# A graph network in one program: the first chunk's permutation and the second plan moved into the placing steps

### Which function is being tuned?

```python
edge_index = jnp.stack([src, dst])
# layer 0: sum of x[src] + relvectors[type] by dst, then a GRU cell
msg = h[edge_src] + relvectors[edge_rel]
red = jax.ops.segment_sum(msg, edge_dst, num_segments=h.shape[0])
gru = _gru_cell(red, h, w_ih, w_hh, b_ih, b_hh)
x = _layernorm(x + gru, axis=-1)
# layer 1: normalized sum over the same edges, by src
vals = deg_rsqrt[src] * deg_rsqrt[dst]
out = jax.ops.segment_sum(vals[:, None] * h[dst], src, num_segments=N)
x = _layernorm(x + out, axis=-1)
```

### What was edited?

Counting is packed into 45 steps (52 rounds, so seven steps have two). Steps 53 and 54 close the counts and still walk. Steps 55 to 106 place. `plan_second` is cut into four pieces, done in steps 56, 58, 60 and 62; the degree roots come in step 57. `split_places` works on 16 columns of each chunk every fourth step, from step 60 to 108. The permutation of chunk 0 begins in step 63: one batch per two steps, 24 batches up to step 111, and the last two in the first merged steps, which otherwise carry none. ScalarE's and TensorE's work is placed to match. So that bank 7 of the accumulators is free for the permutation, the transpose of x goes to bank 2, and it waits for VectorE's addition of the tile before (`s_xpv`). A third set of permutation buffers is used for the last batch, as memory is shared with the placing. The second walk's gather is issued chunk by chunk: the first indices of a chunk are now copied after the last gathers of the chunk before.

```diff
-XB = RND // U * 2
-XP = (NT - 1 - XB) // 2 * U
...
+COUNTING = 45
+CLOSE = FIRST + COUNTING
+PLACE = CLOSE + 2
+PLAN = PLACE + 1
+PERMUTE = PLACE + 8
+BATCHES = (WIN - PERMUTE) // 2
+SPLIT_LAG = 5
+QUAD = SUB // CH * 4
...
-        perm0 = perm_buffers(permuted)
+        def perm_set(hots, buckets):
+            return hots(PB, P, dt=F16), buckets(PB, G, dt=F16), hots(PB, P, dt=F16), hots(PB, P, dt=F16)
+
+        free = again(begin_b, begin_b + SUB * P)
+        hots_a, hots_c = again(0, 3 * C), again(3 * C, end_a)
+        perm0 = [perm_set(hots_a, hots_a), perm_set(free, again(end_a - C, end_a)), perm_set(hots_c, hots_c)]
+        seen = free(2, SUB // 2 * B, dt=F16)
+        floor4 = free(CH, QUAD)
...
+            turns = NG1 // S1
+            for g in range(CH):
+                a = g * turns
+                stage(1, S1 * H1, s_tix, a, a % 2)
+                with pool.Fori(0, turns // 2) as i:
+                    for p in range(2):
+                        issue(1, gdram[:, :], S1, H1, D, s_tix, i * 2 + (a + p), (a + p) % 2)
+                issue(1, gdram[:, :], S1, H1, D, s_tix, a + turns - 1, a % 2, False)
...
-            def split_places():
-
-                floor_of(mask, pos, P)
-                note(V.scalar_tensor_tensor(m16[:, :], mask, -float(P), pos, ALU.mult, ALU.add))
-                for g in range(CH):
+            def split_places(k):
+
+                def cells(a):
+                    return a.rearrange("p (g w) -> p g w", g=CH)[:, :, k * QUAD:(k + 1) * QUAD]
+
+                settle()
+                dve.wait_ge(s_part, (k * 4 + 5) * (SUB // 2))
+                step(V.tensor_scalar(floor4, cells(pos), -(P - 1) / 2, 1.0 / P, ALU.add, ALU.mult))
+                step(V.tensor_scalar(floor4, floor4, MAGIC, None, ALU.add))
+                step(V.tensor_scalar(cells(n16[:, :]), floor4, MAGIC, None, ALU.subtract))
+                step(V.scalar_tensor_tensor(cells(m16[:, :]), cells(n16[:, :]), -float(P), cells(pos),
+                                            ALU.mult, ALU.add))
+
+            def chunk_columns():
+
+                for g in range(1, CH):
                     part = slice(g * G, (g + 1) * G)
-                    note(V.tensor_scalar(n16[:, part], mask[:, part], float(g * G), None, ALU.subtract))
-                settle()
-
-            def plan_second():
+                    step(V.tensor_scalar(n16[:, part], n16[:, part], float(g * G), None, ALU.subtract))
...
+            def plan_nodes():
+
                 dve.wait_ge(s_plan_mm, 2)
-                note(V.tensor_copy(node_t1, ps[:, 5, 0:CH * J1]))
-                note(V.tensor_scalar(node_p1[:, 0:CH * J1], ps[:, 5, 0:CH * J1], float(P), None, ALU.mult))
+                note(V.tensor_copy(node_t1, ps[:, 7, 0:CH * J1]))
+                note(V.tensor_scalar(node_p1[:, 0:CH * J1], ps[:, 7, 0:CH * J1], float(P), None, ALU.mult))
+                settle()
+                dve.sem_inc(s_node_rd, 1)
+
+            def plan_groups():
+
+                dve.wait_ge(s_plan_mm, 3)
...
+            def x_part(j):
+
+                t = (j - FIRST) // 2
+                if (j - FIRST) % 2 and t < NT:
+                    k = t % 2
+                    dve.wait_ge(s_xps[k], (t - k) * 8 + 16)
+                    add_x_part(t, k)
+
+            def counting_step(j):
+
+                for r in counted(j):
+                    counting(r, r % 2)
+                x_part(j)
+
+            def closing_step(j):
+
+                if j == CLOSE:
+                    close_counts()
+                else:
+                    first_places()
+                    buckets_of(0, 0)
+                x_part(j)
+
+            def placing_step(j):
+
+                r = j - PLACE
+                if r < RND:
+                    places(r, r % 2)
+                if r < RND - 1:
+                    buckets_of(r + 1, (r + 1) % 2)
+                if j == PLAN:
+                    plan_columns()
+                if j == PLAN + 1:
+                    degree_roots()
+                if j == PLAN + 2:
+                    plan_nodes()
+                if j == PLAN + 4:
+                    plan_groups()
+                if j == PLAN + 6:
+                    plan_releases()
+                    dve.sem_inc(s_pp, 2)
+                if r >= SPLIT_LAG and (r - SPLIT_LAG) % 4 == 0 and r < SPLIT_LAG + RND:
+                    split_places((r - SPLIT_LAG) // 4)
+                if j == WIN - 2:
+                    chunk_columns()
+                if j >= PERMUTE:
+                    q = (j - PERMUTE) // 2
+                    if (j - PERMUTE) % 2 == 0 and q < BATCHES:
+                        offset_hots(q)
+                    elif (j - PERMUTE) % 2:
+                        bucket_hots(q)
+                x_part(j)
+
+            walk(FIRST, CLOSE, counting_step)
+            walk(CLOSE, PLACE, closing_step)
+            walk(PLACE, WIN, placing_step)
...
-                tiles = node_beside(u, u, tiles, (u, u) if u < 2 else None, u < U - 1)
+                tiles = node_beside(u, u, tiles, BATCHES + u if u < 2 else None, u < U - 1)
             for i in range(4):
                 tiles = tiles_of(i * W8 + (WIN + U + 2))
                 for u in range(W8):
-                    tiles = node_beside(i * W8 + (U + u), u, tiles, batch_at(i, u), u < W8 - 1)
+                    tiles = node_beside(i * W8 + (U + u), u, tiles, None, u < W8 - 1)
...
-                A.copy(xT, ps[:, 7, 0:D]).then_inc(s_xT, 1)
+                A.copy(xT, ps[:, 2, D:2 * D]).then_inc(s_xT, 1)
...
+            for j in range(FIRST, WIN):
+                t, odd = (j - FIRST) // 2, (j - FIRST) % 2
+                if 0 <= j - PLACE < RND:
+                    half_places(j - PLACE)
+                if odd and t + 1 < NT:
+                    copy_x(t + 1)
+                    if t + 3 < NT:
+                        load_x(t + 3, (t + 3) % 2, P if t + 3 < NT - 1 else LAST)
+                if j >= PERMUTE and (j - PERMUTE) // 2 < BATCHES:
+                    scaled((j - PERMUTE) // 2, (j - PERMUTE) % 2)
+                if odd and t < NT:
+                    store_x(t, t % 2, P if t < NT - 1 else LAST)
...
-            act.wait_ge(s_past, 2)
...
+                    pe.wait_ge(s_xpv, t * 2 + 2)
                 for c in range(2):
-                    last = M.transpose(ps[:, 7, c * P:c * P + P], xt[:, k, c * P:c * P + P], ident[:, :])
+                    last = M.transpose(ps[:, 2, D + c * P:D + c * P + P], xt[:, k, c * P:c * P + P], ident[:, :])
...
+            def counting_step(j):
+
+                for r in counted(j):
+                    count_round(r, r % 2)
+                x_unit(j)
+                if j == CLOSE - 1:
+                    clear(4, SUB // 2 * B, False)
+                    clear(5, SUB // 2 * B, False).then_inc(s_deg_mm, 1)
+
+            def closing_step(j):
+
+                if j == CLOSE:
+                    pe.wait_ge(s_degc, 1)
+                    for a in range(2):
+                        last = M.matmul(ps[:, 4 + a, 0:SUB // 2 * B], ones[:, :], degc[:, a, :], start=True, stop=True)
+                    last.then_inc(s_tot, 1)
                 else:
-                    hidden(i * 2 + (first + u // 2))
-
-            def counting(i, u):
-                count_round(i * U + u, u % 2)
-                x_unit(i, u, 0)
-
-            def placing_with_x(i, u):
-                place_round(i * U + (u + 1), (u + 1) % 2)
-                x_unit(i, u, XB)
-
-            def placing_rest(i, u):
-                place_round(i * U + (XP + u + 1), (u + 1) % 2)
-
-            def placing_last(i, u):
-                if u < U - 1:
-                    place_round(i * U + (RND - U + u + 1), (u + 1) % 2)
+                    pe.wait_ge(s_before, 1)
+                    place_round(0, 0)
+                x_unit(j)
+
+            def placing_step(j):
+
+                r = j - PLACE
+                if r < RND - 1:
+                    place_round(r + 1, (r + 1) % 2)
+                if j == PLAN:
+                    plan_nodes()
+                if j == PLAN + 2:
+                    plan_groups()
+                if j == PLAN + 4:
+                    plan_releases()
+                if j == PLAN + 6:
+                    pe.wait_ge(s_plan_rd, 2)
+                    begin_chunk(0)
+                x_unit(j)
+                if j >= PERMUTE + 2 and (j - PERMUTE) % 2 == 0:
+                    q = (j - PERMUTE) // 2 - 1
+                    pe.wait_ge(s_pm, q * 2 + 2)
+                    batch(q, set_of(q))
...
-                    q, slot = now
-                    pe.wait_ge(s_pm, q * 2 + 2)
-                    batch(q, perm0[slot])
+                    pe.wait_ge(s_pm, now * 2 + 2)
+                    batch(now, set_of(now))
...
             sums_over(1, 1)
-            pe.wait_ge(s_past, 2)
-            M.matmul(ps[:, 5, 0:CH * J1], ones[0:NT, :], past1[0:NT].rearrange("p g j -> p (g j)"),
-                     start=True, stop=True)
```

(11 more changed lines are left out.)

269 lines of the change are left out of this document (102 added, 167 removed).

### Where does the old version spend its time?

The page is one execution under the profiler, slowest core; times in us unless marked ns, Lnnn a source line. Parts: engine busy times, 40 slices in busy tenths (PEclk is TensorE's granted clock), DMA queues, the critical chain, the costliest instruction groups (busy, mean ns, idle before and its releaser), DMA issues.

```text
span 2448.7 us, 43994 instructions
## 1 busy us (share of the span) xinstructions
PE 2001.0 (82%) x10013; PEld 1548.1 (63%) x10013; DVE 1745.1 (71%) x2996; ACT 831.4 (34%) x3093; POOL 1628.2 (66%) x1767
## 2 busy tenths in 40 slices
PE   2489898879989769999997589888888888877773
PEld 2366666657666547777774477767676777665552
DVE  5678787788868668888875577767784787544674
ACT  4000000023323226767654366516560665200002
POOL 3677777777777745655510577777777777777774
PEclk7699999989989879999999699999999999999997
DMA  3244444444444335444442433333333333333334
GB/s 97 84 123 149 140 148 143 146 127 149 144 139 145 112 104 148 145 137 141 141 124 79 141 106 107 105 105 106 106 105 105 106 106 105 105 106 106 104 105 149
DMA packets 131522, 296.52 MB, mean 121 GB/s; under 512 B 31024, under 2 KB 64914, under 8 KB 131304
## 3 DMA queue, kind: packets, MB, share of 16 engines
q0 software_dynamic: 80016, 219.06, 31.0%
q10 hardware_dynamic: 35100, 57.62, 7.2%
q1 hardware_dynamic: 16188, 17.21, 2.2%
HBM read 260.91 MB, written 32.85 MB: 120 GB/s over the span
## 4 chain that ended last, share of the span: by engine, by line
PE 34%; POOL 26%; issue 14%; ACT 8%; DMA 8%; DVE 6%; DVEq 1%; SPq 1%; POOLq 0%; ACTq 0%
POOL rows L540 25%; PE ps L1542 19%; ACT rows L1333 6%; DMA rows<-gdram,ids 6%; PE ps L1639 4%; PE ps L1680 3%; DVE rows L700 3%; PE ps L1699 2%; PE ps L1682 2%; PE ps L1671 1%; SPq L398 1%; ACT sums L1482 1%; PE ps L1606 1%; DVEq L761 1%; PE ps L1669 1%
## 5 line engine op out<-in xcount | busy, mean ns | idle before, releaser
L1542 PE MATMUL ps<-rows,onehot 128*128 x5632 | 1372.2, 400 | 206.2 <-SPq L389 124.2
L1542 PEld LDWEIGHTS ps<-rows,onehot 128*128 128x128 f32 x5632 | 1085.8, 197 | 434.3 <-issue 256.2
L540 POOL DMA_INDIRECT rows<-in_x_dram,ids x832 | 796.5, 957 | 344.8 <-issue 245.0
L540 POOL DMA_INDIRECT rows<-gdram,ids x832 | 788.8, 948 | 246.7 <-issue 212.4
L796 DVE TENSOR_TENSOR sums<-sums,ps 128x256 f32 x400 | 168.2, 420 | 332.4 <-PE ps L1542 323.0
L1333 ACT ACTIVATE rows<-rows,a 128x128 f16<-128x128 f16 x624 | 190.8, 388 | 365.7 <-DVE rows L700 365.7
L766 DVE SCALAR_TENSOR_TENSOR onehot<-tkey,node_p,ps 128x512 f32<-128x512 f32 x403 | 298.4, 741 | 13.4 <-issue 10.2
L813 DVE TENSOR_TENSOR sums<-ps,sums 128x800 f16<-128x800 f32 (+1 forms) x156 | 216.3, 1414 | 1.3 <-issue 1.3
L706 DVE SCALAR_TENSOR_TENSOR onehot<-tkey,node_p,ps 128x1024 f32<-128x1024 f32 x154 | 195.7, 1271 | 1.4 <-issue 1.3
L1333 ACT ACTIVATE rows<-rows,b 128x128 f16<-128x128 f16 x624 | 189.5, 386 | 0.0
L1280 ACT COPY sums<-ps 128x256 f32<-128x256 f32 x49 | 18.2, 372 | 502.9 <-PE ps L1598 491.6
(11 more groups left out here) (271 smaller groups left out, 1875.3 us busy)
## 6 DMA issues: line engine op xcount, KB each, us to landing
xpd<-sums ACTq DMA_DIRECT2D x48, 384.0 KB
sums<-xpd ACTq DMA_DIRECT2D x48, 384.0 KB, 3.9
rows<-in_x_dram,ids POOLq DMA_INDIRECT x832, 2.8
rows<-gdram,ids POOLq DMA_INDIRECT x832
xt<-in_x_dram ACTq DMA_DIRECT2D x96, 128.0 KB, 2.2
gdram<-sums ACTq DMA_DIRECT2D x48, 128.0 KB, 1.8
out_dram<-sums SPq DMA_DIRECT2D x6, 896.0 KB
sums<-gdram SPq DMA_DIRECT2D x4, 896.0 KB
```

What stands on the lines that cost most here:

```text
L540: pool.indirect_dma_start(rows[:, at:at + D], None, source, bass.IndirectOffsetOnAxis(ap=ids[:, p, s * h + k:s * h + k + 1], axis=0)).then ...
L1542: prod = M.matmul(ps[:, h, 0:width], onehot[:, u % U, k, :], rows[:, bass.ds(at + k * stride, width)], start=(k == 0), stop=(k == q - 1))
```

### What were the times without the change?

| | |
|---|---|
| median of 3 runs | 2451.86 us (2450.61 to 2453.98) |
| the profiled execution | 2450.72 us |
| its span | 2448.7 us, 43994 instructions |
| TensorE busy | 2001.0 us (82%) |
| VectorE busy | 1745.1 us (71%) |
| GpSimd busy | 1628.2 us (66%) |
| ScalarE busy | 831.4 us (34%) |
| mean granted clock of TensorE | 0.933 of 2.4 GHz |

### What happened to the run time?

Faster: a run takes 2.3% less time than it did.

The changed kernel takes 2392.5 us (median of 4 runs, 2390.4 to 2400.9), the kernel before 2451.2 on the same chip: a ratio of 0.977 (95% interval 0.974 to 0.979), 58.7 us less. The forecast was 2397 in a range of 2386 to 2424. The profiled run is the longest of the four (2400.9 us, span 2399.1). A second profile of the same kernel, with a span of 2390.4, shows what is the first one's own: it evicts step 111 7.7 us later, 5.3 because its gathers are behind and 2.4 because TensorE's walk of that step takes 6.35 us instead of 3.93, granted 0.50, its 1.2 GHz level, up to 858 us. Where it matters I give the number of the second profile too, as "again".

The account below looks back on a forecast made before the run. GpSimd was taken to bound counting, placing and the second walk, TensorE the merged steps. +1 - 23.4 - 33.4 + 1 = -54.8 on 2450.7 gives 2395.9; with 1.1 for the median, 2397 us, range 2386 to 2424.

Parts of the forecast that it names:

- (a): Merged steps: 24 of 26 permutation batches leave, each costing TensorE 1.39 us there, saving 33.4 us together.
- (b): Between the evicts of steps 111 and 112: hole falls from 45.45 to about 22 us, saving 23.4; bounds 17 and 29.
- (c): Steps 53 to 111 with the moved work: VectorE 410 us, level with GpSimd's 407; step 111 evicted about 857, +1 us.
- Rival A: Placing steps: VectorE, not GpSimd, becomes the bound, 1.2 us more per pair, +25 us, giving 2422; chance 0.15.
- (d): Counting steps: seven doubled rounds give VectorE 22 us more, costing nothing because GpSimd keeps its pace.
- (e): Placing steps: TensorE's transpose waits for VectorE's x addition; nothing in the sum, up to 1 us per pair (24 us).
- (f): Second walk's gather loop, cut by chunk: index copy waited for at three borders, 0.2 to 0.5 us each, 1 us charged.
- B: Merged steps keep half their time, chained by ScalarE and VectorE: 9.5 instead of 8.8 us, +24 us, 2421; chance 0.07.
- C: Placing steps: TensorE's batch waits for ScalarE's scalings, 19 us per pair instead of 13.8, +120 us, 2515; chance 0.05.
- D: GpSimd slowed by VectorE's moved operations, gathers 1.05 instead of 0.95 us; +8 to +17 us, 2409; chance 0.08.
- rule against it: Skill's rule that GpSimd cannot write transfer descriptors during VectorE's two-port SBUF-to-SBUF operations; prediction said one gather pair didn't agree.
- E: Better than forecast: step 111 evicted at 851 and the hole at step 112 18 us, giving 2387; chance 0.08.

### Why was the prediction right, point by point?

**(a) Merged steps, 33.4 us.** Right: 32.6 by the traces, and 32.6 by taking them back. The step of 8.78 read from the end of the loop held for all of it.

**(b) The hole, 23.4 us.** Right in order and cause, 2.7 us too small (26.1 by the second profile). The last wait was the load, as said. The term that was mis-sized is the opening: 7.8 us where I took 9.6. (The issue ahead of the load took 0.15 us for my 0.8, and I had rounded 21.6 up to 22.) TensorE's granted clock in it is 1.00 in both profiles, all of it at the 2.4 GHz level; before it was 0.76 (856 to 870 us), after 31 us in which TensorE had worked 22.0. The product of the first node's inputs (L1680 before, L1764 now) shows it: four matmuls in 3.71 us before, in 1.96 now. I had guessed "a somewhat better clock", and the full one is in part luck: in the first profile TensorE was granted 0.50 from 852 to 858 us, just ahead of the opening, and in the trace with the loads ahead the level fell within it. What decides the level is not shown; in the 31 us ahead of the evict of 111 TensorE had worked 23.8 us in the first profile and 29.5 in the second. The load took 4.1 for my 3.9, the way from the gates 6.97 for 6.9. My lower bound of 17 was no bound: with the load early its own terms give 0.4 + 7 + 6.9 = 14.3, and the runs with the loads ahead have 15.36 and 13.68.

**(c) The placing steps, +1 us.** The end was right, 851.9 and 859.6 us for a forecast of 857. The table of stretches shows VectorE, not GpSimd, as the pace of steps 64 to 106: 99% busy, 27.1 us in each four steps (13.6 a pair, forecast 13.8), while GpSimd waited 12 times, 3.7 us in all, for a group to come free. From the changed kernel's table of waits, 553 to 825 us (us in total, times, longest):

```profile
POOL rows L546 <- SPq L414: 3.7, 12, 0.3
...
PE ps L1633 <- DVE sums L823: 8.8, 9, 1.2
```

Rival A's mechanism was thus there, at its point of balance: VectorE's sum and GpSimd's pace are equal within 1%, and GpSimd has the last word in steps 107 to 111, where VectorE has no placing rounds any more (the batches go on). Taking away the plan or the batches moved step 111 by less than the traces of one kernel differ. That it cost nothing rests on those last steps; the run with the spare additions put ahead shows what 0.8 us more a step would have done.

**(d) Counting rounds.** Right: VectorE 253.85 of 290 us and GpSimd at its pace (238 instructions in 290 us, 1.22 us each, 1.21); step 52 at 443.6, before 443.1.

**(e) TensorE's new wait.** Right, by two runs: it is there, 8.8 us, and free.

**(f) Borders, 1 us.** Mis-sized, 2.3 us for my 1: 0.78 us each. I took 0.2 to 0.5 as the copy and a hand-over. The start of the second walk in the trace of before has the same pair, with 0.89 between copy and gather; it was there to be read and I did not:

```profile
1365.07 0.19 POOL L522 COPY ids<-tidx 128x16 int32<-128x16 int32 x1 [126.16 <-DMA gdram<-sums]
1366.15 0.97 POOL L540 DMA_INDIRECT rows<-gdram,ids  x1 [0.89 <-POOL ids L522]
```

**The rivals.** B is out (8.76 us a merged step). C is out: ScalarE never holds the batch; its own waits in the placing steps are for VectorE (49.8 us of L1347) and for TensorE's transpose (41.7). D's price is out, its mechanism is not. GpSimd's gathers alone in the placing stretch, busy us and number, changed kernel, second profile:

```profile
553.00:825.00 272.00, 204.56 (x214) 1.00 0.48 142
```

and this is the kernel before, the same view:

```profile
521.00:756.00 235.00, 176.40 (x184) 0.97 0.48 144
```

A gather takes 0.956 us on the mean in the second profile, 0.977 in the first (207.18 us for 212), 0.959 before; D wanted 1.05. But the mean hides single gathers that are held up, and the traces say by what. Changed kernel, order of time:

```profile
553.57 0.57 DVE L890 TENSOR_TENSOR sums<-sums 128x800 f16<-128x800 f16 x1
553.86 1.10 POOL L546 DMA_INDIRECT rows<-in_x_dram,ids  x1 [0.30 <-issue]
...
702.37 0.57 DVE L890 TENSOR_TENSOR sums<-sums 128x800 f16<-128x800 f16 x1
702.40 1.36 POOL L546 DMA_INDIRECT rows<-in_x_dram,ids  x1 [0.30 <-issue]
```

Both gathers began while VectorE was in L890, whose inputs and output all lie in SBUF, and both end 0.82 us after L890 does. The same holds in general: 54 gathers of the kernel before and 76 and 63 of the two profiles of the changed one take more than 1.0 us. Each of these 193 began inside a VectorE operation that reads SBUF alone, and ended 0.79 to 0.85 us after it. Of the 2488 gathers that began well inside an operation that reads PSUM (as most of the placing steps' sum does), none took more than 0.98 us; nor did one that began inside a reduction, 119 of them. The Trainium skill's rule ("SBUF — State Buffer", section "SBUF: two separate sides"), that a VectorE operation in a two-port mode, or with two inputs in SBUF against a GpSimd operation that reads SBUF, and GpSimd lock a shared pair of ports, so that the one that comes second waits for the other's whole instruction, is thus borne out here for GpSimd as the second. My "rule against it" read a pair that could not show it: the gather at 511.03 began ahead of the operation at 511.19, and the operation that was running when it began ended 0.13 us later, so that 0.82 us more make just its usual 0.95. The gather at 522.10 in the earlier trace rows, 1.25 us long, began inside such an operation (L867, 521.95 to 522.52), and I passed over it. The price is small: up to step 111 the long gathers add 4.3 us before, 10.1 in the first profile of the changed kernel and 4.8 in the second.

E (2387: step 111 at 851, the hole at 18) was as near as the forecast, 5 us below the measured time where that was 5 above.

**The sum.** -54.8 forecast; by the second profile -3.9 for (c), -26.1 for (b), -32.3 for steps 112 to 151, +4.1 behind them, which is -58.2. From the first evict to that of step 111 it was 747.8 us before, 753.4 and 745.9 in the two profiles after: (c) lies between -1.9 and +5.6, with my +1 inside it, and more than that the traces don't tell. Of the last term 2.3 are the borders and 0.8 lies between the walks; 1.0 has no name.

### What carries over to other kernels?

Before moving work into a stretch that another engine bounds, add up the receiving engine's whole sum there: here it came out level with the pace, the 24 batches and the plan went in free, and 0.4 us more a step would have cost 17 us or more (an estimate from the 34.7 us for 0.77; in the dear place 0.37 us more cost 39). Read the price of a new border or start from the place where the trace already has one. And when an operation is put into a full stream, look at what follows it: a wait for one's own result just ahead of register loads cost more than the operation.
